# Low halves of the attention probabilities: all 256 subtractions on POOL instead of every second one

### Which function is being tuned?

```python
h = jnp.maximum(_layernorm(x, axis=-1), 0.0)
q = jnp.einsum('nd,hdk->hnk', node_matrix, Wqs)
k = jnp.einsum('nd,hdk->hnk', node_matrix, Wks)
v = jnp.einsum('nd,hdk->hnk', node_matrix, Wvs)
scores = jnp.einsum('hqk,hmk->hqm', q, k) * kd ** (-0.5)
scores = scores + IDENTITY_BIAS * eye - MASK_VAL * (1.0 - adj)
att = jax.nn.softmax(scores, axis=-1)
x = x + jnp.einsum('hqm,hmk,hko->qo', att, v, Wo)
...
deg = adj.sum(axis=1)
dis = (deg + EPS) ** (-0.5)
a_norm = dis[:, None] * adj * dis[None, :]
x = x + (a_norm @ h) @ W.T + b
```

### What was edited?

`pool_step` decides for each of the 32 steps of a head which engine subtracts. It now says POOL for all, so that the semaphore of DVE's low halves is never raised nor waited for; the waits of ACT and PE on a low half all go to POOL's.

```diff
     def pool_step(s):
-        return s % 2 == 1
+        return True
...
             dve_n, pool_n = lo_count(H - 1, ST - 1)
-            act.wait_ge(lo_dve, dve_n)
+            if dve_n:
+                act.wait_ge(lo_dve, dve_n)
             act.wait_ge(lo_pool, pool_n)
```

### Where does the old version spend its time?

One profiled execution on the slowest core, in us unless ns is written; L12 is line 12 of the kernel. 1 busy time (PEld: TensorE's weight loads), 2 busy tenths in 40 slices (PEclk: granted clock), 3 DMA queues, 4 the chain that ended last, 5 costly groups with the idle time before them and its releaser, 6 DMA issues.

```text
span 965.1 us, 21910 instructions
## 1 busy us (share of the span) xinstructions
PE 859.3 (89%) x8038; PEld 519.1 (54%) x8164; DVE 768.7 (80%) x1776; ACT 622.6 (65%) x617; POOL 304.4 (32%) x155
## 2 busy tenths in 40 slices
PE   2677899989998999899989998899999998987898
PEld 2434455555555555555555555455555565765455
DVE  7899988888888888778887887888888866788522
ACT  5677477757775777467756774677567786764310
POOL 0000234323332443233433342333333344543100
PEclk9789999999999999999999999999999998999999
DMA  9887123303330333023312340133123330000001
GB/s 283 312 293 311 45 98 115 123 19 110 110 130 5 109 111 126 9 88 110 119 37 88 110 132 26 67 131 110 46 71 127 110 127 2 1 1 2 1 22 65
DMA packets 34506, 94.12 MB, mean 98 GB/s; under 512 B 8928, under 2 KB 15968, under 8 KB 32352
## 3 DMA queue, kind: packets, MB, share of 16 engines
q1 hardware_dynamic: 34400, 92.68, 28.5%
HBM read 82.18 MB, written 10.49 MB: 96 GB/s over the span
## 4 chain that ended last, share of the span: by engine, by line
issue 41%; POOL 22%; PE 13%; DVE 3%; ACT 2%; POOLq 0%; ACTq 0%; DVEq 0%
POOL work L412 22%; PE aux_ps L1065 2%; PE scores_ps L1111 2%; PE scores_ps L1130 1%; PE acc_ps L1111 1%; PE aux_ps L1111 1%; PE acc_ps L1020 1%; PE scores_ps L1001 1%; PE scores_ps L1002 1%; PE scores_ps L1003 1%; PE aux_ps L1053 1%; PE acc_ps L1022 1%; ACT work L490 1%; ACT work L486 1%; DVE hT L769 0%
## 5 line engine op out<-in xcount | busy, mean ns | idle before, releaser
L412 POOL TENSOR_TENSOR work<-work 128x1024 f16<-128x1024 f32 x128 | 278.8, 2178 | 446.6 <-ACT work L490 446.6
L486 ACT ACTIVATE work<-scores_ps 128x1024 f32<-128x1024 f32 x256 | 262.1, 1024 | 216.6 <-PE scores_ps L1003 132.6
L660 DVE CUSTOM_DVE_ANT_0 junk<-aux_ps,mask_row 128x512 bf16<-128x512 f32 x464 | 301.7, 687 | 59.9 <-PE aux_ps L955 54.8
L490 ACT ACTIVATE work<-work 128x1024 f16<-128x1024 f32 x256 | 271.0, 1058 | 24.4 <-ACT work L486 1.4
L1020 PE MATMUL acc_ps<-values,work 128*128 128x129 f16 x2048 | 222.4, 223 | 8.8 <-DVE o_sum L717 6.7
L1022 PE MATMUL acc_ps<-values,work 128*128 128x65 f16 x2048 | 214.7, 195 | 0.0
L1020 PEld LDWEIGHTS acc_ps<-values,work 128*128 128x128 f16 x2048 | 188.8, 99 | 35.3 <-issue 9.7
L1001 PE MATMUL scores_ps<-packs 128*128 128x512 f16 x512 | 196.5, 384 | 10.1 <-issue 6.0
L1022 PEld LDWEIGHTS acc_ps<-values,work 128*128 128x128 f16 x2048 | 185.2, 99 | 28.7 <-issue 1.4
L1002 PE MATMUL scores_ps<-packs 65*128 65x512 f16 x512 | 197.0, 385 | 0.0
L955 PE MATMUL aux_ps<-packs 128*128 128x512 f16 x512 | 168.7, 386 | 31.6 <-DVE cmax L660 24.8
(11 more groups left out here) (130 smaller groups left out, 710.9 us busy)
## 6 DMA issues: line engine op xcount, KB each, us to landing
mask_row<-mask_rows SPq DMA_DIRECT2D x112, 512.0 KB, 3.3
heads_out<-in_adj_dram SPq DMA_DIRECT2D x16, 1024.0 KB, 7.9
mask_rows<-packs SPq DMA_DIRECT2D x12, 512.0 KB, 5.0
work<-in_x_dram SPq DMA_DIRECT2D x4, 512.0 KB, 5.5
mask_rows<-mask_row SPq DMA_DIRECT2D x4, 512.0 KB, 6.8
packs<-in_x_dram SPq DMA_DIRECT2D x1, 2048.0 KB, 9.7
out_dram<-packs SPq DMA_DIRECT2D x16, 128.0 KB, 1.7
work<-in_L_gnn_Wqs_dram SPq DMA_DIRECT2D x2, 256.0 KB, 6.4
```

The costliest lines, as they stand in the source:

```text
L412: g.tensor_tensor(prob_lo(s), prob(s), prob_hi(s), ALU.subtract).then_inc(lo_pool, 1)
L486: a.activation(prob(s), sc_flat(s), ACT.Exp).then_inc(exp_done, 1)
L490: a.activation(prob_hi(s), prob(s), ACT.Copy).then_inc(hi_done, 1)
L660: v.tensor_tensor_reduce(out=junk[:, c * QB:(c + 1) * QB], in0=aux_ps[:, c, :], in1=rows[:, quarter * QB:(quarter + 1) * QB], scale=1.0, s ...
```

### How long did it take before?

| what | us |
|---|---|
| three runs | 959.12, 961.7, 970.28 |
| median of the three | 961.7 |
| span of the profiled execution | 965.1 |
| busy in that span: PE / DVE / ACT / POOL | 859.3 / 768.7 / 622.6 / 304.4 |

### Faster or slower?

Change in run time: +2.6%.

| kernel | median us | runs, us | ratio to before, 95% interval |
|---|---|---|---|
| before | 960.43 | 959.12 to 970.28 | |
| after | 990.33 | 988.72 to 993.14 | 1.0259 (1.0216 to 1.0301) |

The forecast was 935 us. The two medians alone give 3.1%, the ratio, taken over fast runs, 2.6%. Beside the later experiments the kernel before took 963.5 to 966.9 us in the median, so those are judged by their ratios too. POOL's busy time rose as forecast, from 304.4 to 580.2 us, in a span of 991.3 us. DVE's fell from 768.7 to 693.0 us, by 75.7 us only, though 157.2 us of subtractions had left it. By the sum of their durations DVE's other operations took 67.0 us more, 40.8 us of it the copies of the projections; the rest of the difference is that the subtractions had overlapped their neighbours at the edges.

A forecast was written before the change was run, and what follows sets the result against it. No engine was taken as full, but DVE's queue as the one others wait for. Of 81.5 us of waits 33 us were counted as gain, less 6 us in the last head, leaving 27 us: 935 us, between 905 and 970 us.

The forecast's parts named there:

- POOL has room, and a low half that comes 0.9 us later is mostly off the path: In the 8 heads: POOL works 2.13 us of each 3.0 us step, and products use a low half three steps later.
- PE's and ACT's waits for DVE, 81.5 us, shrink by 40%, 33 us: In the heads: PE waits 59.6 us for row maxima, ACT 21.9 us for low halves; 33 us counted as gain.
- Nothing is set against the gain for DVE's other operations: On DVE: 128 subtractions, 157.2 us, leave; the sum has no term for its remaining operations taking longer.
- The last head costs 6 us, because POOL waits there for high halves of head outputs: In the last head: POOL waits 26.2 us for DVE's high halves; its probabilities stand behind those waits, 6 us lost.
- The strongest way to the other side: POOL's subtractions stretch to 3.022 us by meeting more DVE work: On POOL: 256 subtractions take 774 us against 763 us, last-head waits add 13 us: about 985 us; slower, chance 0.16.

### Why was the prediction wrong?

The step that failed is a term that the sum put at nothing: it took DVE's remaining operations to last as long as before. The main cause of the loss: while POOL subtracts, DVE's copies between SBUF tiles, its multiplications of two SBUF tiles and its restoring of the mask wait for the subtraction to end, and at three places PE waits for what stands behind them in DVE's queue. A copy of 64 x 1024 fp16 took 0.42 us beside an idle POOL and 2.26 us beside a subtraction of 2.13 us. With only the subtractions of steps 0 and 2 of each head moved to POOL, 16 of the 128, the kernel was already slower by 2.4% (985.7 us); with only that of step 18 moved, 8 of them, by 1.6% (980.1 us); with only the last head's moved, by 0.7% (972.0 us). The three shares add up to 4.6%, more than the 2.6% of the whole change. One reason is that the rest of the moved subtractions is a gain: with those three places left as they were and all else on POOL the kernel took 950.6 us, 1.3% under the one before. The shares don't simply add, since 4.6% less 1.3% is still 3.3%.

Part of both numbers goes with PE's granted clock, whose mean was 0.970 in the trace before, 0.964 after and 0.980 in that best version. At nearly one clock the differences are smaller: the changed kernel took 988.7 us at 0.969 and the one before 970.0 to 971.5 us at 0.970; the best version took 956.3 and 958.1 us at 0.975 and the one before, beside it, 962.5 to 967.7 us at 0.975. So some 18 of the 30 us and about half of the gain are there at equal clock. In head 4 the clock was lower after two waits of PE, of 1.64 and 1.74 us (0.57 and 0.68 in the mean of 4 us, 1.00 ahead of them; the last section). That the rest follows from such waits is the author's estimate; no run separates the two.

Step by step:

- *POOL has room, and a low half that comes 0.9 us later is mostly off the path.* Right. The median subtraction stayed at 2.132 us, and ACT waited 7.3 us in all for POOL. Lateness as such costs little: with 219 of the 256 on POOL the kernel was faster.
- *PE's and ACT's waits for DVE, 81.5 us, shrink by 40%, 33 us.* The direction was right, the size wrong. PE's wait for the row maxima fell from 59.6 to 36.1 us and ACT's for DVE's low halves vanished, but the 24 of a head's 32 steps that lie away from the held places became shorter by only 2.1 us together, 12.5 us over the six heads averaged, and the best version gained 12.9 us in all. The second thing that failed was to count waits of PE as time of the kernel. An added product of 0.22 us in 26 steps of each head lengthened 15 of them by the full 0.2 us: there PE sets the pace, and a shorter wait ahead of one product only becomes DVE waiting for the next (its idle time ahead of the maxima grew from 59.9 to 138.7 us).
- *Nothing is set against the gain for DVE's other operations.* This is the term that was missing, and it turned the sign. They took 67.0 us more, 40.8 us of it the copies. The time went where PE waits for what follows: PE's wait for the addition that frees its sums in PSUM grew from 11.0 to 45.7 us. The trace of the kernel before had the sign: a multiplication of 128 x 256 lasted 2.13 us right beside a POOL subtraction and 0.42 us elsewhere, and one copy of 16 on its line 2.26 against 0.42 us (durations as shortest, median, longest, in ns):

```profile
L635 DVE COPY packs<-split_lo x16: 422/422/2264, 35.7 to 693.4; 64x1024 f16<-64x1024 f16 x16
```

  The prediction looked only at the mean of a line and at what POOL's own subtraction took at worst.
- *The last head costs 6 us, because POOL waits there for high halves of head outputs.* The size was right by luck, 6.7 us with that head alone changed; the reason wasn't. That wait fell from 26.2 to 6.8 us. What grew was PE's wait at two evacuations (where DVE takes finished sums out of PSUM), which came 2.5 and 2.0 us later because they stand behind the restoring of the mask and its diagonal blocks on DVE (2.56 us an operation instead of 0.65 ahead of the first). This is read from the traces; the run changed the whole head.
- *The strongest way to the other side: POOL's subtractions stretch to 3.022 us by meeting more DVE work.* The time that this gave, 985 us, was near by luck: POOL did not stretch (2.17 us in the mean before and after). The meeting was named, but the engine that waited was DVE.

A held operation costs time through what stands behind it. In the best version the multiplications that close an evacuation were held longer than in the kernel before (1.17 against 0.85 us in the mean), and it was faster all the same. With half of the copies (those of the next head's second projection) moved behind the evacuation, where POOL no longer met them, the changed kernel took 984.4 us, 6 us less, which is not clear of the noise; but the long step at a head's start fell from 11.0 to 7.6 us in its trace. The same move of code in the kernel before only made a copy the held operation in place of a multiplication, and changed nothing (ratio 0.9997). Rewriting the held multiplication so that it reads PSUM took its hold away but lengthened the evacuation, and the time stayed at 988.1 us.

Open: how much of the loss is the clock; and why the run with the last head alone put back shows no gain in time (ratio 1.0259, with an interval of 0.6% to either side), although its last head is 5 us shorter in the trace.

### What carries over to other kernels?

When work moves to POOL, list DVE's operations between SBUF tiles that will run beside it, and ask what waits behind each in DVE's queue; here that was the price, and not the longer duration of the moved work. Look in the trace before for the longest duration of such an operation, not its mean: one of 2.26 us beside a median of 0.42 us is the sign. Then move the work in all steps but those few: here three steps of 32, and the division of the last head, decided between 2.6% slower and 1.3% faster.

### What did the runs show of the hardware?

POOL held DVE up far more than DVE held POOL. With 256 subtractions instead of 128 POOL's mean stayed at 2.17 us, against a median of 2.13 us and a longest of 3.10 us, while DVE's other operations took 67.0 us more in all and its copies between SBUF tiles went from 0.42 to 2.26 us; a copy that takes every second element was held as well, 0.76 us in the median and 2.67 us at most.

PE's granted clock was lower after two short waits. In the kernel after, in head 4, it was at full speed, 1.00, from 546 to 558 us. At step 19 PE waited 1.74 us, until 558.86 us; in the 4 us from 558 us the mean of the clock was 0.68 (stretches of the span; busy us of PE, PE's weight loads, DVE, ACT and POOL, granted clock, DMA share, GB/s):

```profile
552.00:558.00 6.00, 5.12 (x50) 2.82 (x47) 5.23 (x12) 4.83 (x5) 4.69 (x3) 1.00 0.27 91
558.00:562.00 4.00, 3.14 (x28) 2.20 (x29) 2.02 (x5) 1.02 (x1) 2.12 (x1) 0.68 0.41 131
562.00:566.00 4.00, 4.00 (x32) 2.13 (x31) 2.60 (x8) 2.62 (x3) 2.13 (x1) 0.89 0.00 0
```

Score products of 512 columns started 0.22 us apart before the wait (555.16 and 555.38 us) and 0.43 us apart after it (559.79 and 560.22 us); two products of that width that took 0.59 us together at 554.52 us took 1.03 us at 561.97 us. At step 3 of the same head PE waited 1.64 us, until 507.24 us, and the clock's mean was 0.57 from 508 to 512 us, after 1.00 from 496 to 508 us. After a wait of 1.33 us, until 513.35 us, it was 1.00 from 512 to 516 us, so not every short wait was followed by a lower clock.
